# A decoder layer's scan stage: one pair add fewer, the output sums re-timed, half of the key remainders on GpSimd

### Which function is being tuned?

```python
# scan: y of a channel is the sum over 16 states of h * C
h = dA_t * h + dBx_t
y = jnp.einsum('bdn,bn->bd', h, C_t)
# attention: keys and values of context and x, keys normalised per head
k = (kv @ Wk).reshape(...);  v = (kv @ Wv).reshape(...)
k = k * rsqrt(mean(k * k) + 1e-6)
```

### What was edited?

The second pair add of every step is dropped: the second output sum takes the four states of W[2] and of W[3] by itself, 8 products for each half in place of 4. The code for the first output sum is put behind the two key blocks of quarter 4r + 3. ACT copies `yp[0]` out in quarter 4j + 4, before the second output sum, which now waits for that copy (`y_ev`) and for the last quarter's product; DVE's `y_add` comes one quarter earlier. For the first key block of tiles 0 to 6, ACT writes, besides the high half, a full float32 copy scaled by `rk` into a buffer of its own (`kf`, 2 KB per partition), which is then the bank's last reader; POOL subtracts the high half from it, at the place where the second pair add stood. DVE keeps the remainder of the second key block, and both of tile 7.

```diff
+        kf = RA.view(DM)
...
@@ SP, turn_k
-                sp.wait_ge(S["k_lo"], 2 * j + blk + 1)
+                if blk == 0 and j < CT - 1:
+                    sp.wait_ge(S["k_lo_p"], j + 1)
+                else:
+                    sp.wait_ge(S["k_lo"], k_lows(j, blk))
@@ POOL
+            def k_low(j):
+
+                pool.wait_ge(S["k_f"], j + 1)
+                pool.tensor_tensor(kf.rearrange("p (h d) -> p h d", h=4), ...
...
             for j in range(1, STEPS):
-                pair_add(j - 1, 1)
+                if j > 1:
+                    k_low(j - 2)
                 if j < STEPS - 1:
                     u_of(j + 1)
                 ahead(j + 1, 0)
...
-            pair_add(STEPS - 1, 1)
+            k_low(CT - 2)
             rk_of(CT - 1)
@@ ACT
+            def k_full(j):
+
+                if j:
+                    act.wait_ge(S["k_lo_p"], j)
+                for h in range(4):
+                    last = act.activation(kf[:, h * HD:(h + 1) * HD], kvb[0][:, h * HD:(h + 1) * HD], ACT.Copy,
+                                          scale=rk[:, h:h + 1])
+                last.then_inc(S["k_f"], 1)
...
+                if (Q - KV_FROM) % 4 == 3 and Q > KV_FROM:
+                    k_full((Q - KV_FROM) // 4)
-                if c == 2:
+                if c == 1:
+                    if j:
+                        act.wait_ge(S["y_mm"], 2 * j - 1)
                     x_skip(j)
-                if c == 3 and j:
+                ctx_kv(Q)
+                if c == 0 and j:
                     y_evac(j - 1)
-                ctx_kv(Q)
             act.wait_ge(S["xd_ready"], STEPS)
             xT_high(0, False)
+            y_evac(STEPS - 1)
             ctx_kv(QUARTERS)
-            y_evac(STEPS - 1)
@@ DVE
                     if at == 1:
-                        k_low(r, 0, kvb[0])
                         k_low(r, 1, kvb[1])
...
-                if c == 3 and j:
+                if c == 2 and j:
                     y_add(j - 1)
@@ PE, y_sum
-                pe.wait_ge(S["pair_added"], 2 * j + pair + 1)
+                if pair == 0:
+                    pe.wait_ge(S["pair_added"], j + 1)
+                else:
+                    pe.wait_ge(S["y_ev"], j + 1)
+                    pe.wait_ge(S["g_ready"], NCH * j + NCH)
+                terms = [(k, n) for k in ((1,), (2, 3))[pair] for n in range(NPC)]
@@ PE, ctx_block
-                    if r:
-                        pe.wait_ge(S["k_lo"], 2 * r + blk - 1)
+                    if r and blk == 0:
+                        pe.wait_ge(S["k_f"], r)
+                    elif r:
+                        pe.wait_ge(S["k_lo"], k_lows(r - 1, 1))
@@ PE, loop
-                if c == 0 and j:
-                    if j == 1:
-                        pe.wait_ge(S["split_v"], 10)
-                    y_sum(j - 1, 0)
+                if Q == NCH:
+                    pe.wait_ge(S["split_v"], 10)
+                    y_sum(0, 0)
...
                         ctx_block(r, 0)
                         ctx_block(r, 1)
+                        if j:
+                            y_sum(j, 0)
...
                 if c == 1 and j:
                     y_sum(j - 1, 1)
-            y_sum(STEPS - 1, 0)
             y_sum(STEPS - 1, 1)
```

More of the change, by code:

```diff
@@ L50, with k_lows @@
 KV_FROM = 3
+def k_lows(j, blk):
+    return j + blk if j < CT - 1 else CT + 2 * (j - CT + 1) + blk
 def decoder_layer(nc, xT, pieces, wx, wdt, dtb, alog, dskip, qnw, knw, wa, wb,
@@ L204, in decoder_layer @@
             "zc_ready", "y_ev", "xd_ready", "u_ready", "dA_ready", "dBx_ready", "h_ready", "g_ready", "pair_added", "y_mm",
-            "r_ev", "kv_mm", "k_sq", "rk_tmp", "k_r", "k_hi", "k_lo", "v_hi", "v_lo",
+            "r_ev", "kv_mm", "k_sq", "rk_tmp", "k_r", "k_hi", "k_f", "k_lo_p", "k_lo", "v_hi", "v_lo",
             "ln_st", "ln_mv", "ln_eps", "ln_rstd", "ln_x", "xT_tr", "xT_hi", "xT_lo", "xT_f",
@@ L379, in rk_of @@
                 if j:
-                    pool.wait_ge(S["k_lo"], 2 * j)
+                    pool.wait_ge(S["k_lo"], k_lows(j - 1, 1))
+                    pool.wait_ge(S["k_f"], min(j, CT - 1))
                 pool.tensor_scalar(rk[:, :], ssk[:, :], 1.0 / HD, RMS_EPS, ALU.mult, ALU.add).then_inc(S["rk_tmp"], 1)
@@ L401, in dBx, with pair_add @@
                                    ub, ALU.mult).then_inc(S["dBx_ready"], 1)
-            def pair_add(j, pair):
+            def pair_add(j):
                 W = Wset[j % 2]
-                pool.wait_ge(S["g_ready"], NCH * j + 2 * pair + 2)
-                pool.tensor_tensor(W[2 * pair + 1], W[2 * pair + 1], W[2 * pair], ALU.add).then_inc(S["pair_added"], 1)
+                pool.wait_ge(S["g_ready"], NCH * j + 2)
+                pool.tensor_tensor(W[1], W[1], W[0], ALU.add).then_inc(S["pair_added"], 1)
+            def k_low(j):
+                pool.wait_ge(S["k_f"], j + 1)
+                pool.tensor_tensor(khl[0][:, :, 1, :], kf.rearrange("p (h d) -> p h d", h=4), khl[0][:, :, 0, :],
+                                   ALU.subtract).then_inc(S["k_lo_p"], 1)
             def w_piece(s, i, c, free=None):
@@ L447, in _ @@
             split(3)
-            pair_add(0, 0)
+            pair_add(0)
             split(4)
@@ L460, in _ @@
                 ahead(j + 1, 1)
-                pair_add(j, 0)
+                pair_add(j)
                 if j == 2:
@@ L592, in y_evac @@
                 b, i = j // HC, j % HC
-                act.wait_ge(S["y_mm"], 2 * j + 2)
+                act.wait_ge(S["y_mm"], 2 * j + 1)
                 act.activation(x1[:, 2 * b:2 * b + 2, i * P:(i + 1) * P], yp[0], ACT.Copy).then_inc(S["y_ev"], 1)
@@ L861, in y_add @@
                 part = x1[:, 2 * b:2 * b + 2, i * P:(i + 1) * P]
-                dve.wait_ge(S["y_ev"], j + 1)
+                dve.wait_ge(S["y_mm"], 2 * j + 2)
                 dve.tensor_tensor(part, part, yp[1], ALU.add).then_inc(S["r_ev"], 1)
@@ L1143, in y_sum @@
                         pe.matmul(yp[0][:, t, :], xd[:, t * P:(t + 1) * P], ident[:, :], start=True, stop=False)
-                    for n in range(NPC):
+                    for k, n in terms:
                         at = n * SX + t * P
-                        last = pe.matmul(yp[pair][:, t, :], W[2 * pair + 1][:, at:at + P], ident[:, :],
-                                         start=(pair == 1 and n == 0), stop=(n == NPC - 1))
+                        last = pe.matmul(yp[pair][:, t, :], W[k][:, at:at + P], ident[:, :],
+                                         start=(pair == 1 and (k, n) == terms[0]), stop=((k, n) == terms[-1]))
                 last.then_inc(S["y_mm"], 1)
@@ L1222, in keys @@
                     if t:
-                        pe.wait_ge(S["k_lo"], 2 * j + blk - 1)
+                        pe.wait_ge(S["k_lo"], k_lows(j - 1, blk))
                     kv_block(j, blk, lambda a, c: xh[a][:, c, t * P:(t + 1) * P], PC_K + 4 * blk, kvp[blk])
@@ L1228, in vals @@
                 if t == 0:
-                    pe.wait_ge(S["k_lo"], 2 * CT)
+                    pe.wait_ge(S["k_lo"], k_lows(CT - 1, 1))
                 for blk in range(2):
```

### Where does the old version spend its time?

The page is one execution under the profiler, slowest core; times in us unless marked ns, Lnnn a source line. Parts: engine busy times, 40 slices in busy tenths (PEclk is TensorE's granted clock), DMA queues, the critical chain, the costliest instruction groups (busy, mean ns, idle before and its releaser), DMA issues.

```text
span 802.9 us, 14634 instructions
## 1 busy us (share of the span) xinstructions
PE 729.3 (91%) x5448; PEld 450.4 (56%) x5448; DVE 592.9 (74%) x997; ACT 473.5 (59%) x1054; POOL 394.8 (49%) x347
## 2 busy tenths in 40 slices
PE   5459878889998999999999999999999998889995
PEld 2136444455445666676766766766666666544442
DVE  4998999994246886776876876877867768357665
ACT  4874687665456775675775764865766757123221
POOL 2799999945205325315225423442352254057881
PEclk8699999999999999999999999999999999999998
DMA  7801652214345888797795885984985878612211
GB/s 232 356 1 28 159 102 34 45 28 131 53 96 172 145 179 159 124 175 142 139 166 120 173 160 107 185 164 92 191 156 111 168 160 159 144 53 68 95 47 52
DMA packets 246451, 101.83 MB, mean 127 GB/s; under 512 B 230048, under 2 KB 230112, under 8 KB 245488
## 3 DMA queue, kind: packets, MB, share of 16 engines
q1 hardware_dynamic: 244432, 100.76, 58.4%
q10 hardware_dynamic: 1952, 0.19, 0.2%
HBM read 43.18 MB, written 1.11 MB: 55 GB/s over the span
## 4 chain that ended last, share of the span: by engine, by line
PE 47%; DVE 30%; ACT 8%; issue 6%; POOL 5%; DMA 3%; SPq 1%; ACTq 0%; DVEq 0%; POOLq 0%
PE SR L1426 9%; PE POG L1278 9%; DVE mx L983 6%; PE POG L1319 6%; PE POG L1255 5%; DVE SR L870 5%; DVE RA L963 4%; PE SR L1293 4%; PE POG L1129 3%; DVE negb L994 2%; DVE RB L963 2%; PE SR L1129 2%; PE SR L1298 2%; POOL RB L400 2%; PE SR L1264 2%
## 5 line engine op out<-in xcount | busy, mean ns | idle before, releaser
L723 ACT ACTIVATE RB<-SR,negb,cq 128x768 f32<-128x768 f32 x128 | 126.9, 991 | 132.1 <-DVE negb L994 130.3
L481 POOL TENSOR_TENSOR cq<-ssq,half 128x4 f32<-128x4 f32 x32 | 33.3, 1039 | 228.8 <-DVE ssq L957 228.8
L419 POOL TENSOR_TENSOR RB<-RB 128x512 f16<-128x512 f32 x96 | 136.7, 1424 | 8.0
L983 DVE TENSOR_REDUCE mx<-SR 128x1 f32<-128x768 f32 x128 | 121.3, 948 | 0.0
L1319 PE MATMUL POG<-RA,RB 128*128 128x128 f16 x768 | 105.7, 219 | 0.0
L1293 PE MATMUL SR<-kTc,RA 128*128 128x512 f16 x384 | 104.4, 381 | 0.9 <-ACT RB L723 0.9
L1319 PE MATMUL POG<-RA,Vc_hi 128*128 128x128 f16 x1024 | 92.8, 220 | 8.6 <-DMA RA<-RB 2.9
L417 POOL TENSOR_SCALAR RB<-RB 128x512 f16<-128x512 f32 x96 | 65.2, 679 | 53.5 <-PE POG L1278 39.4
L1319 PEld LDWEIGHTS POG<-RA,Vc_hi 128*128 128x128 f16 x1024 | 72.7, 98 | 26.7 <-issue 7.3
L1426 PE MATMUL SR<-RB 128*128 128x512 f16 x384 | 83.5, 379 | 2.8 <-DVE RB L897 1.7
L1255 PE MATMUL POG<-RB 128*128 128x512 f16 x360 | 82.6, 379 | 0.0
(11 more groups left out here) (145 smaller groups left out, 1292.6 us busy)
## 6 DMA issues: line engine op xcount, KB each, us to landing
RB<-wa SPq DMA_DIRECT2D x48, 256.0 KB, 3.8
RB<-wb SPq DMA_DIRECT2D x48, 256.0 KB, 3.7
RB<-scratch SPq DMA_DIRECT2D x16, 512.0 KB, 6.0
kTc<-pieces SPq DMA_DIRECT2D x4, 1024.0 KB, 8.4
RA<-be SPq DMA_DIRECT2D x1, 2048.0 KB, 8.2
RB<-xT SPq DMA_DIRECT2D x4, 256.0 KB, 3.8
Vc_hi<-pieces SPq DMA_DIRECT2D x1, 1024.0 KB, 17.8
RB<-pieces SPq DMA_DIRECT2D x1, 1024.0 KB, 19.7
```

The lines of the kernel that those rows point to most:

```text
L419: last = pool.tensor_tensor(w[1][:, c, :], f[:, c, :], w[0][:, c, :], ALU.subtract)
L723: act.activation(Pb[s % RING], ring(ph + s)[0], ACT.Exp, scale=cq[:, h, t:t + 1], bias=negb[:, s:s + 1], accum_out=lsum[:, s:s + 1]).then_ ...
L983: dve.reduce_max(mx[:, s:s + 1], ring(ph + s)[0], AX.X).then_inc(S["mx_done"], 1)
```

### How fast was the old version?

| | us |
|---|---|
| median of 3 runs | 804.32 (802.47 to 805.65) |
| the profiled execution | 804.72 |
| its span, first to last instruction | 802.9 |
| busy in the span: PE / DVE / ACT / POOL | 729.3 / 592.9 / 473.5 / 394.8 |
| mean granted TensorE clock, of full speed | 0.976 |

### What was predicted before the run?

The prediction took POOL to bound the stage until about 100 us and DVE later. It summed -6.2 (DVE's remainders), +0.5 (new loop) and +2.4 (tail) to -3.3, so 801.0 us, range 798.0 to 805.0.

### What happened to the run time?

About level: a run takes 0.29% less time than it did.

The changed kernel takes 802.25 us (median of 22 runs, 800.11 to 805.64) against 804.71 for the kernel before (22 runs, 802.47 to 807.52): ratio 0.9971, 95% interval 0.9962 to 0.9981, so 1.5 to 3.1 us less. It is a real gain, and smaller than the 0.5% that the prediction took for the least that can be told. The forecast was -3.3. Where along the stage the gain arises came out near the forecast; which part of the change earns it did not.

The account below looks back on a forecast made before the run.

Parts of the forecast that it names:

- What bounds the kernel before: Scan stage: POOL until about 100 us, then DVE in the later steps, with POOL right behind it.
- signs of being wrong: High halves released by DMA, key blocks waiting over 1 us for the copy every step, or an unchanged tail start.
- sign of being right: Among several: DVE's settled step at 16.4 to 16.9 us instead of 17.45.
- DVE's six half remainders: Tiles ahead of quarter 30's product: DVE sheds 1.04 us in each of six, -6.2 us in all.
- the early steps: Up to tile 3: must bring three times 1.04 us, value remainder moving from 115.25 to 112.1; the two paths agree.
- The loop: First sum through POOL, ACT and PE's key blocks: 16.9 us, 0.5 above DVE's step, costing +0.5 once, tiles 3 to 4.
- The tail: Last second sum, uncovered on PE: 1.8 us for eight products plus 0.6 for the new wait, +2.4 in all.
- The re-ordering: First output sum, earlier skip term and `y_add`: costs and gains nothing, in the forecast at zero.
- The clock's fall at tile 2: PE's key blocks of tile 2 after a wait: 1.87 us more than 5.17, as before.
- The loss of POOL to DVE's split: Early POOL instruction held up by DVE's subtraction, 1.06 us, kept; if it fell on DVE, about 1 us better.
- (b): Early steps bring nothing because transposes behind chunks land late; only tiles 3 to 5 count: 802.5 to 804, chance 0.20.
- (c): Slower: POOL's late remainder and serial transposes hold up the high halves from tiles 3, 4, 5: 809 us, chance 0.08.

Follow-up runs that it names:

- e10: Kernel before with only the second pair add dropped, sums at the old times, both remainders on DVE: 801.49 us, ratio 0.9967.
- e1: Changed kernel without the full copy, both key remainders on DVE again, dropped add and new sum times kept: 803.29 us, ratio 0.9980.
- e6: Changed kernel with the full copy for tiles 3 to 6 alone, DVE taking both remainders of tiles 0 to 2: 797.96 us, ratio 0.9918.
- e7: Changed kernel without the full copy, `rk` ahead of the next step's first POOL product, tile 1's transposes behind the second B chunk: 802.22 us, ratio 0.9965.
- e11: Changed kernel with the late copy of e6, the order of e7 and the tail of e8 together: 794.38 us, ratio 0.9871.
- e12: Changed kernel run once more, unaltered, for a second trace: 800.12 us beside 802.72 for the kernel before.
- e4: Changed kernel with the second pair add kept in the last step alone: 801.68 us, ratio 0.9968.
- e9: Kernel before with only the new times of the sums, both pair adds on POOL, both remainders on DVE: 804.28 us, ratio 1.0003.
- e3: Changed kernel with `rk` ahead of the next step's first product on POOL: 804.93 us, ratio 1.0006.
- e5: e3 with POOL's remainder of tile 1 two products earlier and both tile 1 transposes issued behind the second B chunk: 799.37 us, ratio 0.9931.
- e8: e5 with the last step's second pair add kept, last value block ahead of the last sum, last transposes before weight loads: 797.41 us, ratio 0.9899.

### Why the prediction came out as it did

**What bounds the kernel before: shown.** Until 100 us it is POOL, later DVE. One part that relieves POOL (alone in e10, with the new times in e1) brings 4.0 to 4.2 us by tile 3 and nothing in the steps behind; the copy on top of it, which relieves DVE, brings 4.1 to 4.8 in the four steps behind tile 3 (72.5 in e1 and 73.2 in e10, 68.4 after) and nothing ahead of them.

**Along the stage the forecast was near.** Counted from the first scan, its times for tile 2's key blocks, tile 3's and the transposes of x are 55.27, 74.07 and 141.17. The second trace has 55.55, 74.35 and 141.93, the first, with its delayed tile 0, 56.07, 75.44 and 142.97. So the transposes of x came 4.9 and 3.9 us earlier than before, for 5.7 forecast. Of its signs of being wrong none came: the high halves waited for DMA 0.19 us once, and the full copy held PE up by 0.76 to 1.05 us at the key blocks of tiles 3 to 6. One sign of being right failed, DVE's settled step at 16.4 to 16.9: the step takes 17.1.

**The price of the parts was wrong.** The sum gives -6.2 to DVE's six half remainders and has no term for the dropped add, which was only to let the early steps keep pace. The runs price it otherwise:

- The copy for tiles 3 to 6 brings what the forecast put on three halves, 3.1 us: without and with it the transposes of x start at 142.85 and 139.78 (e1, e6), and in the other order at 140.57 and 137.48 (e7, e11).
- The halves of tiles 0 to 2 bring nothing; the copy for these tiles costs 2.2 to 3.2 (139.78 in e6, 141.93 and 142.97 with all the copies).
- The dropped add brings 3.7 to 4.0 by itself (143.19 in e10, 142.85 in e1).

So in this order of work the whole copy changes the end of the stage by -1.3 to +0.1 us, not by -6. That the early steps were to bring just what DVE's first three halves shed, both ending at 112.1, was a coincidence: the early path runs through POOL, ACT and PE, and without the copy the same steps end 3.1 to 4.2 us earlier (tile 3 at 71.25 in e1). The nearness of the sum is partly luck, as a gain that it has no term for stands in for halves that brought nothing.

What the copy costs early is seen at tile 2. POOL's `rk` and PE's key blocks in e1, then `rk` in e12:

```profile
74.70 1.65 POOL L389 TENSOR_TENSOR rk<-rk,half 128x8 f32<-128x8 f32 x1
80.05 7.04 PE L1150 MATMUL POG<-RA 128*128 128x512 f16 x24 [2.06 <-DVE RA L868]
```

```profile
75.92 1.65 POOL L393 TENSOR_TENSOR rk<-rk,half 128x8 f32<-128x8 f32 x1
```

Counted from the first scans (26.90 and 27.00), this step of `rk` starts 1.1 us later with the copy, with POOL's subtraction (1.18 us) ahead of it. From there to the key blocks it is 6.63 us (82.55 in e12) instead of 5.35, as the copy comes behind the high halves and the exponentials, where DVE's remainder follows the high halves at once. Together that is the 2.4 us between e1 and e12 at tile 2. e6 and e11, which keep the copy out of the first three tiles, get both gains.

**The loop was right, its reach was not.** 17.09 measured for 16.9 forecast. But it sets the three steps from tile 3 to tile 6 (17.19, 17.08, 17.09), where the prediction let it decide once and gave the others to DVE with its statistics and norm. These extras now lie in the 0.8 us of a step that the loop leaves DVE: DVE is busy for 16.95 of 17.09 us from tile 5 to tile 6. In the last step, 17.05 us, PE is busy all the time. From tile 3 to the transposes of x 67.5 us were measured for 67.1 forecast: the longer loop and the free extras nearly cancel, which is luck too.

**The tail: right.** +2.36 for +2.4. Of it 1.78 is there without the new wait (e10), and e4 gives 1.8 back; the other 0.58 was forecast as 0.6, and the wait before the last sum is 0.47.

**The re-ordering: right.** e9 is 1.0003 [0.9987, 1.0019].

**Clock and the shared port.** The clock's fall at tile 2 was in the forecast at +1.9; measured +2.0 (7.34 against 5.35) and +1.5 (6.86). The prediction counted on it because the clock fell after a shorter wait in the kernel before, 2.46 us at tile 2. It passed over another row of that trace: after 2.61 us, a longer wait, tile 3's blocks took 5.35:

```profile
102.43 5.35 PE L1129 MATMUL POG<-RA 128*128 128x512 f16 x24 [2.61 <-DVE RA L847]
```

So the fall could not be counted on; it came in both traces of the changed kernel.

The loss of POOL to DVE's split came back, earlier, on another instruction. First DVE's row in order of time, then POOL's:

```profile
73.33 1.32 DVE L829 TENSOR_TENSOR RA<-RB,RA 128x1024 f16<-128x1024 f32 x1
```

```profile
73.64 3.22 POOL L410 TENSOR_TENSOR RB<-RB,Vc_lo 128x1024 f32<-128x1024 f32 x1
```

POOL's product began while DVE's subtraction ran until 74.65 and took 3.22 us instead of 2.35: 0.87 lost, near the 1.01 that the two rows overlap. The Trainium skill (SBUF — State Buffer, "Who interferes with whom") says that a DVE instruction with two inputs in SBUF contends with a GpSimd instruction that reads SBUF, that the port pair they share is an exclusive lock, and that the order of issue decides who blocks. This trace agrees: POOL began second and lost. In the second trace POOL lost again, this time u, which took 1.76 us at 71.37 instead of 0.72. The loss did not pass to DVE, so the gain of about 1 us that the prediction hung on that is not there. It did pass in e1, where POOL's product began first (71.12) and DVE's subtraction took 2.30 us; in e3, where DVE's row starts 0.03 us ahead of POOL's, DVE lost all the same (1.84), so starts that near each other do not tell who loses.

**Rivals.** (b), early steps that bring nothing, is what the early stretch of the first trace does, but for another reason than late transposes: ACT waited for tile 1's only 0.19 us. (c) did not decide in the changed kernel; it showed once the loop was made shorter (e3).

### What carries over to other kernels?

Where one engine bounds the early steps and another the late ones, price a relief by stretch, and ask of each new hand-over whether it lengthens the chain in the stretch where its engine was not the bound. A part that looks worthless beside another can be worth keeping in half of the loop: leaving the copy out of three of seven tiles made 798 of 802. When a loop is shortened, look up what is issued in order behind a late instruction on the DMA queue; two transposes moved ahead of two chunks, with POOL's remainder for one of them moved ahead of two products, brought the next key blocks 5.0 us forward (tile 3, e3 to e5), and the ratio from 1.0006 to 0.9931.

### What did the runs show of the hardware?

The clock did not fall after every wait of the same length. In e1 PE waited 2.07 us ahead of tile 6's key blocks, in e7 2.06; the granted clock of the 3.5 us behind was 0.60 in the one and full in the other, and the blocks took 7.04 and 5.35 us. In e3 a wait of 3.22 us at tile 2 left the blocks at 5.35, in e5 one of 3.30 at the same tile was followed by 7.04. What parts these was not tried. First e1, then e7, windows with columns as in the earlier trace rows:

```profile
151.89:155.39 3.50, 3.50 (x10) 1.31 (x11) 3.46 (x6) 0.95 (x3) 3.50 (x2) 0.60 0.69 132
```

```profile
151.33:154.83 3.50, 3.50 (x17) 1.61 (x18) 3.47 (x6) 0.95 (x3) 3.36 (x4) 1.00 0.69 131
```

Tile 0's key blocks, early in the stage, took 5.34 us in ten of the fourteen traces and 5.59 to 6.35 in four, the changed kernel's own among them in one of its two; in three of the four (after, e4, e8) tile 3 then started 1 to 2 us later than in the nearest trace without it, in e6 it did not. From the first scores to the end the traces differ by up to 5 us with the same code there (558.1 to 562.8 us in the fourteen, the end of the span less the start of the scores), so an effect of 1 to 2 us in a stage is read from the stage, not from the time of a run.
